# The last experts' down product, transposed and made from rounded parts

## The edit

In the last stage alone, ScalarE rounds each chunk's down weights and hidden values into float32r tiles (`wd_hi`, `hidden_hi`), and VectorE subtracts these from the originals (`wd_lo`, `hidden_lo`). The down product of chunks 0 to 23 is made transposed, features on partitions and 512 tokens wide, in three products for each half of the features; it stands two chunks behind gate and up instead of one. The last chunk keeps the old form, in banks 0 and 1. The transposed sum is copied to SBUF, transposed back by TensorE into banks 2 and 3, and added to `y` in a second row of four adds. Loads of down weights also wait for the rest of the chunk that held the buffer.

```diff
+        if self.lag == 2:
+            self.hidden_hi, self.hidden_lo = (tile(f"{n}_{b}", [P, 2, S], F32R) for n in ("hidden_hi", "hidden_lo"))
+            self.wd_hi, self.wd_lo = (tile(f"{n}_{b}", [P, 2, D], F32R) for n in ("wd_hi", "wd_lo"))
+            self.yT = tile(f"yT_{b}", [P, DC, S])
...
             if BUFS <= k + 1 < CH:
+                if self.lag == 2:
+                    sp.wait_ge(m.wd_lo_ready, k - 1)
                 self.load_d(sp, k + 1)
...
+    def down_turned(self, pe, n):
+        m = self.m
+        pe.wait_ge(m.wd_lo_ready, n + 1)
+        pe.wait_ge(m.hidden_hi_ready, n + 1)
+        terms = [(c, w, self.hidden_hi) for c in range(DC) for w in (self.wd_hi, self.wd_lo)] + [(c, self.wd_hi, self.hidden_lo) for c in range(DC)]
+        for i, (c, w, hidden) in enumerate(terms):
+            if i == 2 * DC:
+                pe.wait_ge(m.hidden_lo_ready, n + 1)
+            last = pe.matmul(self.ps[4 + c][:, :], w[:, n % 2, c * P:(c + 1) * P], hidden[:, n % 2, :],
+                             start=(n == 0 and i % 2 == 0 and i < 2 * DC), stop=(n == CH - 2 and i >= 2 * DC))
+        last.then_inc(m.turned_done, 1)
+
+    def last_down(self, pe):
+        m, b, n = self.m, self.b, CH - 1
+        pe.wait_ge(m.wd_in[n % BUFS], b * (16 * LOADS[n % BUFS]) + 16 * (n // BUFS + 1))
+        pe.wait_ge(m.hidden_ready, b * CH + (n + 3))
+        for t in range(TB):
+            last = pe.matmul(self.ps[t // 2][:, (t % 2) * D:(t % 2 + 1) * D], self.hidden[:, n % 2, t * P:(t + 1) * P],
+                             self.wd[:, n % BUFS, :], start=(t % 2 == 0), stop=(t % 2 == 1))
+        last.then_inc(m.down_done, 1)
+
+    def turn_back(self, pe, ident):
+        for c in range(DC):
+            pe.wait_ge(self.m.yT_saved, c + 1)
+            for t in range(TB):
+                last = pe.transpose(self.ps[2 + t // 2][:, (t % 2) * D + c * P:(t % 2) * D + (c + 1) * P],
+                                    self.yT[:, c, t * P:(t + 1) * P], ident[:, :])
+        last.then_inc(self.m.y_done, 1)
+
+    def save_yT(self, act):
+        act.wait_ge(self.m.turned_done, CH - 1)
+        for c in range(DC):
+            act.activation(self.yT[:, c, :], self.ps[4 + c][:, :], ACT.Copy).then_inc(self.m.yT_saved, 1)
+
+    def round_parts(self, act, n):
+        m, b = self.m, self.b
+        if n >= 2:
+            act.wait_ge(m.turned_done, n - 1)
+        act.wait_ge(m.wd_in[n % BUFS], b * (16 * LOADS[n % BUFS]) + 16 * (n // BUFS + 1))
+        act.activation(self.wd_hi[:, n % 2, :], self.wd[:, n % BUFS, :], ACT.Copy).then_inc(m.wd_hi_ready, 1)
+        act.wait_ge(m.hidden_ready, b * CH + (n + 3))
+        act.activation(self.hidden_hi[:, n % 2, :], self.hidden[:, n % 2, :], ACT.Copy).then_inc(m.hidden_hi_ready, 1)
+
+    def rest_parts(self, dve, n):
+        m = self.m
+        dve.wait_ge(m.wd_hi_ready, n + 1)
+        dve.tensor_tensor(self.wd_lo[:, n % 2, :], self.wd[:, n % BUFS, :], self.wd_hi[:, n % 2, :].bitcast(F32), ALU.subtract).then_inc(m.wd_lo_ready, 1)
+        dve.wait_ge(m.hidden_hi_ready, n + 1)
+        dve.tensor_tensor(self.hidden_lo[:, n % 2, :], self.hidden[:, n % 2, :], self.hidden_hi[:, n % 2, :].bitcast(F32), ALU.subtract) \
+           .then_inc(m.hidden_lo_ready, 1)
+
+    def result_turned(self, dve):
+        m, b = self.m, self.b
+        dve.wait_ge(m.down_done, b + 1)
+        dve.wait_ge(m.y_whole, b * TB + TB)
+        for t in range(TB):
+            dve.tensor_tensor(m.y[:, t, :], m.y[:, t, :], self.ps[t // 2][:, (t % 2) * D:(t % 2 + 1) * D], ALU.add).then_inc(m.y_begun, 1)
+        dve.wait_ge(m.y_done, 1)
+        for t in range(TB):
+            dve.wait_ge(m.y_begun, t + 1)
+            dve.tensor_tensor(m.y[:, t, :], m.y[:, t, :], self.ps[2 + t // 2][:, (t % 2) * D:(t % 2 + 1) * D], ALU.add) \
+               .then_inc(m.result_ready, 1)
...
             for n in range(CH):
                 x.gate_up(pe, n)
-                if n:
-                    x.down(pe, n - 1)
+                if n > 1:
+                    x.down_turned(pe, n - 2)
                 if n == 1:
                     router.transpose(pe, consts[0])
-            x.down(pe, CH - 1)
+            x.down_turned(pe, CH - 2)
+            x.last_down(pe)
+            x.turn_back(pe, consts[0])
...
                 x.silu(act, n)
                 if n == 0:
                     router.exponentials(act)
+                if n > 0:
+                    x.round_parts(act, n - 1)
+            x.save_yT(act)
...
             for n in range(CH):
+                if n > 0:
+                    x.rest_parts(dve, n - 1)
                 x.hide(dve, n)
                 if n == 0:
                     router.normalise(dve)
                 if n == 1:
                     router.keep_transposed(dve)
-            x.result(dve)
+            x.result_turned(dve)
```

More of the change, by code:

```diff
@@ L362, in shared @@
     m.gu_done, m.silu_done, m.weighted_ready, m.hidden_ready = sem("gu_done"), sem("silu_done"), sem("weighted_ready"), sem("hidden_ready")
+    m.hidden_hi_ready, m.hidden_lo_ready, m.yT_saved, m.y_done = sem("hidden_hi_ready"), sem("hidden_lo_ready"), sem("yT_saved"), sem("y_done")
+    m.wd_hi_ready, m.wd_lo_ready, m.turned_done, m.y_begun = sem("wd_hi_ready"), sem("wd_lo_ready"), sem("turned_done"), sem("y_begun")
     m.down_done, m.result_ready, m.out_stored = sem("down_done"), sem("result_ready"), sem("out_stored")
```

## What the kernel has to compute

```python
h = rmsnorm(x, ln2_w); t = h.reshape(-1, d)          # 256 features
probs = softmax(t @ gate_w.T)                        # 16 experts
topv, topi = top_k(probs, 6); topv = topv / sum(topv)
cw = zeros((T, E)).at[arange(T)[:, None], topi].add(topv)
g = einsum('td,eid->eti', t, eg_w)                   # i = 176
u = einsum('td,eid->eti', t, eu_w)
hh = silu(g) * u
routed = einsum('eti,edi,te->td', hh, ed_w, cw)
shared = silu(t @ sg_w.T) * (t @ su_w.T) @ sd_w.T    # 352 wide
out = x + (routed + shared)
```

## Baseline

| what | value |
|---|---|
| time, median of 3 runs | 2008.12 us (2001.43 to 2009.08) |
| profiled execution, own time | 2004.42 us |
| its span in the profile | 2002.6 us |
| TensorE busy, share of the span | 1811.3 us, 90% |
| VectorE busy | 1347.8 us, 67% |
| ScalarE busy | 1030.1 us, 51% |
| GpSimd busy | 618.5 us, 31% |
| last stage, 1940 to 1990 us: TensorE, VectorE, ScalarE, GpSimd busy | 50.00, 7.57, 6.57, 14.93 us of 50 |
| granted TensorE clock, 1881 to 1891 us / 1891 to 2002.6 us | 0.72 / 1.00 |

### Its profile

How to read it: one execution, slowest core, us unless ns; L and a number is a source line. 1 busy time by engine, 2 the same in 40 slices (tenths; PEclk the granted TensorE clock), 3 DMA queues, 4 the chain that set the end, 5 groups by cost and what they waited for, 6 DMA issues and landing times. The chain is left out here.

```text
span 2002.6 us, 26486 instructions
## 1 busy us (share of the span) xinstructions
PE 1811.3 (90%) x8514; PEld 1480.7 (74%) x8514; DVE 1347.8 (67%) x4175; ACT 1030.1 (51%) x2458; POOL 618.5 (31%) x1048
## 2 busy tenths in 40 slices
PE   7765589999899899999999989999999989999898
PEld 6654467778777777778777777777777777777787
DVE  4999975444999975443899995443899996443311
ACT  3766545552666654552577653553467753554111
POOL 0544515540344331220234431221243441221022
PEclk9886799999999999999999999999999999999899
DMA  4222217731322213221222223220232221420264
GB/s 134 79 79 95 90 65 265 249 121 51 101 87 98 93 61 116 81 68 42 73 93 93 92 98 106 74 74 11 72 117 92 93 84 58 143 74 22 97 209 150
DMA packets 87097, 195.27 MB, mean 98 GB/s; under 512 B 10352, under 2 KB 37744, under 8 KB 86960
## 3 DMA queue, kind: packets, MB, share of 16 engines
q1 hardware_dynamic: 84272, 191.47, 28.5%
q10 hardware_dynamic: 2688, 2.11, 0.4%
HBM read 165.62 MB, written 27.92 MB: 97 GB/s over the span
## 5 line engine op out<-in xcount | busy, mean ns | idle before, releaser
L580 PE MATMUL bank<-tT_hi,w_parts 128*128 128x512 f32 x800 | 289.8, 422 | 19.6 <-ACT act_g L598 10.2
L1299 DVE BATCH_NORM_STATS2 bn_True<-r_True 128x6 f32<-128x512 f32 x432 | 268.9, 693 | 2.3 <-ACT r_True L1143 2.3
L890 POOL TENSOR_SCALAR r_True<-R_True,tau_True 128x256 f32<-128x256 f32 x432 | 197.7, 479 | 171.0 <-DVE tau_True L1325 171.0
L1143 ACT ACTIVATE r_True<-R_True,neg_tau_True 128x256 f32<-128x256 f32 x432 | 179.4, 498 | 85.3 <-DVE tau_True L1325 85.3
L563 POOL TENSOR_TENSOR act_g<-act_g,cwB 128x512 f32<-128x512 f32 x88 | 112.1, 1274 | 351.2 <-ACT act_g L598 351.2
L1593 POOL TENSOR_SCALAR prob_of<-prob_of,rinv_of 128x128 f32<-128x128 f32 x192 | 101.1, 547 | 332.7 <-DVE rinv_of L1787 332.7
L945 PE MATMUL bank<-fold_G,wT_True 128*128 128x256 f32 x768 | 175.7, 382 | 26.5 <-ACT R_True L1133 18.1
L580 PEld LDWEIGHTS bank<-tT_hi,w_parts 128*128 128x128 f32 x800 | 153.7, 192 | 58.1 <-DVE hidden L606 13.4
L1133 ACT ACTIVATE R_True<-bank,one_less_max_True 128x256 f32<-128x256 f32 x288 | 112.0, 472 | 155.6 <-DVE one_less_max_True L1279 155.6
L590 PE MATMUL bank<-wd,hidden 128*128 128x256 f32 x800 | 189.2, 380 | 1.2 <-DVE hidden L606 1.2
L945 PEld LDWEIGHTS bank<-fold_G,wT_True 128*128 128x128 f32 x768 | 143.0, 190 | 52.0 <-issue 25.7
(11 more groups left out here) (266 smaller groups left out, 3834.0 us busy)
## 6 DMA issues: line engine op xcount, KB each, us to landing
w_parts<-halves SPq DMA_DIRECT2D x132, 512.0 KB, 3.4
first_w<-halves SPq DMA_DIRECT2D x32, 512.0 KB, 3.3
w_parts<-halves SPq DMA_DIRECT2D x16, 1024.0 KB, 5.7
halves<-parts_beside_first SPq DMA_DIRECT2D x25, 512.0 KB, 2.9
wd<-in_wd SPq DMA_DIRECT2D x100, 128.0 KB, 3.4
halves<-parts_False SPq DMA_DIRECT2D x24, 512.0 KB, 2.9
cwB<-cw_dram SPq DMA_DIRECT2D x32, 256.0 KB, 3.9
tT<-in_units SPq DMA_DIRECT2D x25, 256.0 KB, 3.6
```

The source lines that it names most:

```text
L580: last = pe.matmul(self.ps[bank[which]][:, :], self.wgu[:, n % BUFS, w, which, c, :], t[:, c, :], start=(i == 0), stop=(i == len(terms) - 1))
L890: last = pool.tensor_scalar(r[:, i, j, e, :], R[:, pair[i], j, e, :], BIG, tau[:, i, 2 * j + e:2 * j + e + 1], ALU.min, ALU.max)
L1143: last = act.activation(r[:, i, j, e, :], R[:, pair[i], j, e, :], ACT.Relu, bias=neg_tau[:, pair[i], 2 * j + e:2 * j + e + 1])
L1299: dve.bn_stats(bn[:, k % 2, i, j, :], r[:, i, j, :, :].rearrange("p e n -> p n e")).then_inc(m.stats_done, 1)
```

## Timing with the edit

Run time stayed within half a per cent, down by 0.31%.

The changed kernel took 1999.68 us (median of 18 runs, 1996.06 to 2006.77), the kernel before in the same series 2006.53 us (18 runs, 2000.32 to 2010.34); the two medians lie 6.85 us apart. As a ratio of the runs of both series it is 0.9969, with a 95% interval of 0.996 to 0.9979, or 6.2 us less (4.2 to 8.0). The profiled execution took 1996.68 us, its span 1994.9 us.

The account below looks back on a forecast made before the run. TensorE was taken to bound the last 110 us. A gain of 7.4 us less 1.5 (front) and 1.7 (end) left about 4.2; with 0.5 off for the clock the forecast was 2004.4 us, range 1997.5 to 2009.5.

Parts of the forecast that it names:

- a gain of 7.4 us over 20 chunks: Steady part, chunk 4 to 24: down product falls from 1.73 to 1.37 us, so 89.5 us become 82.1.
- 1.5 at the front: Before chunk 4: routing weights' copy ends near 1893.7 us, not 1892.2, so the load and chunk 4 are 1.5 us late.
- 1.7 at the end: After the last down product: eight transposes and four more adds come behind it, about 1.7 us.
- 0.5 for the clock: Ahead of chunk 4: TensorE idles and its clock may fall; 0.5 us taken off the gain.
- The other engines: Each period: ScalarE about 1.6 and VectorE about 1.8 us of work, so neither should hold TensorE up.
- TensorE's wait, put at 3.6 us: Ahead of chunk 4: TensorE idles some 3.6 us in the changed kernel, as the load comes late.
- TensorE works without a gap over the last 110 us: Last 110 us of the kernel before: TensorE bounds it; a chunk costs 2.73 us gate and up plus 1.73 down.

## Afterwards

### Why the prediction was right, and where its terms were off

The forecast was a time within 0.5%, slightly shorter, from a gain of 7.4 us over 20 chunks, less 1.5 at the front, 1.7 at the end and 0.5 for the clock: 2004.4 us. The kernel took 1999.68 us against 2006.53, a ratio of 0.9969 (0.996 to 0.9979), 6.2 us less.

**Main cause.** While TensorE is full, a chunk's down product fell from 1.73 to 1.36 us, because its operands have the float32r form; 20 chunks, from the end of chunk 4's gate and up to that of chunk 24's, went from 89.22 to 81.61 us, a gain of 7.61. That was forecast as 7.4 from what the gate and up matmuls take in the same form. With the parts still made but the old product put back, 20 chunks took 89.22 us again. The form does most of it: with rounded parts, but twelve matmuls of 256 columns instead of six of 512, they took 83.62 us. So 5.6 us come from the form and 2.0 from the width, and the kernel that was not turned took 1999.01 us, no slower than the changed one. The Trainium skill states on its page "FP8 and Floating Point Precision", section "TensorE Precision Notes", that true float32 makes four passes through the array; the traces agree roughly in their times: one plain product of 256 columns took two records of 0.216 us, 3.6 times the 0.119 us of one in float32r form. No run shows how many passes either makes.

**The other engines.** It was estimated that rounding and rests bring ScalarE to 1.6 and VectorE to 1.8 us of work in each period, and that neither holds TensorE up. ScalarE had 1.5 us and VectorE 2.5, because the weight rest took 1.38 us beside GpSimd's product instead of 0.42; in the steady periods of 4.08 us TensorE still waited for neither.

**The front.** It was said that VectorE's new order makes the copy of the routing weights, and so the load and chunk 4, 1.5 us late. The mechanism held: the copy ended 6.81 us after chunk 0's silu instead of 5.62 to 5.67, and TensorE waited 2.51 us for the load. With the copy alone moved ahead of chunk 0's rest and chunk 1's product the wait fell to 0.23 us and chunk 4's gate and up ended 2.26 us sooner after the silu. The size was too large: the copy was 1.1 to 1.2 us late, and chunk 4 by 0.98 us against a second profile of the kernel before (0.47 against the first, whose load took 5.44 us against 4.8). TensorE's wait, put at 3.6 us, was 2.51.

**The end.** It was said that TensorE works without a gap over the last 110 us of the kernel before. It does so for the first 100 (100.03 us busy of 100.2), up to the end of the last gate and up; in the 10 us behind that, where the end lies, it is busy for 3.7. It was also said that eight transposes and four more adds come behind the last down product, about 1.7 us. From the end of the last gate and up to the last add it took 8.53 us instead of 6.31, which is 2.22 more, and not in this way. The transposes back cost nothing: they ran under the first four adds. The second four adds cost about 1.3 us, and 0.9 us lay ahead of the last down product, where the prediction saw no cost: it held that rounding on ScalarE and VectorE would not hold TensorE up. In the steady part that is true, but at the end the rest of chunk 23's weights met GpSimd's last product, ran 1.37 us, and TensorE waited 1.03 us for it. Made ahead of that product, and 1.6 us sooner, the same rest took 0.41 us, TensorE's wait was gone, and the end fell from 8.53 to 7.66 us. The Trainium skill states on its page "SBUF — State Buffer", section "Who interferes with whom", that a VectorE instruction with two SBUF inputs contends with a GpSimd instruction that reads SBUF, and calls the ports that they share an exclusive lock; 0.41 against 1.37 us agrees with it.

**The clock.** The 0.5 us taken off for a fall of the clock was not spent: in the 10 us around the wait of 2.51 us the granted clock was 1.00, the upper of the two levels, and chunk 4's gate and up took 3.02 us against 3.01 before.

**The sum.** 7.61 less 0.98 less 2.22 is 4.4 us, near the 4.2 forecast before the clock. That it is so near is in part luck: the front gave back 0.5 us less than forecast and the end 0.5 us more, for a reason that the forecast did not have. The whole time fell by 6.2 us (4.2 to 8.0), which covers it. The last stage was 4.8 to 5.5 us shorter in the profiles. What goes beyond 4.4 there lies in the slow load of the first profile and in the first chunk, which up to its silu took 4.80 us against 5.18 and 5.34; in the other profiles of kernels that make the parts it took 4.68 to 5.34 us, so this is scatter. What the whole time fell by beyond the stage is not explained; the stage began at 1881.21 and at 1877.40 us in two profiles of the kernel before, so single executions differ by up to 3.8 us in what lies ahead of it. The absolute forecast was 4.7 us too high, 1.6 us of it because three runs had put the kernel before at 2008.12 us and eighteen put it at 2006.53.

### What to carry to other kernels

Where TensorE was full, splitting plain float32 operands into float32r parts and rests paid even with three products for one (1.36 or 1.43 us for 1.73); here other engines made the parts ahead of need. The wider form is worth its transposes back only if the loop is long (2.0 us gained over 20 chunks, 1.28 paid once), and here the whole times do not tell the two forms apart (1999.68 against 1999.01 us). New work in an engine's queue is better placed behind whatever starts a long chain elsewhere: here a 0.68 us copy that stood behind three instructions instead of ahead of them cost 2.3 us of front. And work that is hidden while a loop runs can come back in its last round, where nothing is left to hide it: here VectorE's weight rest made TensorE wait 1.03 us. The end of a loop has to be costed by itself.

### What the runs showed of the hardware that was not expected

In a trace the recorded length of a weight load, 0.19 us, is not the interval at which loads can follow each other: with 256 columns per matmul they followed every 0.11 to 0.12 us. The Trainium skill, page "TensorE: Matmul & The Clock Gate", section "LDWEIGHTS (loading the stationary operand)", gives the number of columns divided by 1.2 as the time of a load in ns; for 128 columns that makes about 107 ns, an estimate from the page's formula. The spacing agrees with it roughly, the recorded length does not.

A VectorE instruction started 0.2 us after a GpSimd product of 1.30 us and took 1.38 us in place of 0.42: it ended 0.28 us after that product, which fits an instruction that stood still while GpSimd ran. The same instruction for the same chunk took 0.42 us where GpSimd's product started behind it, and 1.37 us where that product had started 0.2 us ahead of it. The delay goes the other way too: in two traces a GpSimd product of 1.3 us that started 0.2 us into VectorE's subtraction for the hidden values' rest took 1.57 and 1.60 us.
